# Row sums taken from the second product, five of ten row pairs made on chip instead of four, and their blocks placed by three engines

## The chip, the cores and the metric

One Trainium2 chip, one core. The metric is the device time of one execution in microseconds (us), as the median of several runs. Times inside the execution come from one profiled execution. The engines are TensorE (PE, with its weight loads shown apart as PEld), VectorE (DVE), ScalarE (ACT), GpSimd (POOL) and SyncE (SP), which here only issues transfers.

## The reference

`x` is 5120 x 64, `adj` is 5120 x 5120, all float32. Two layers follow each other, each closed by a residual and a layer norm:

```
# layer 0
e   = x + par * (diag * x) @ W          # users and items with their own par, diag, W
h   = adj @ (adj.T @ e)
out = layernorm(h) * ln_gamma + ln_beta + x
x   = layernorm(x + out)
# layer 1
u_intra = tanh([x, t] @ W1 + b1) @ W2 + b2
XB      = x @ B.T
u_comm  = adj @ XB - adj.sum(axis=1, keepdims=True) * XB
x       = layernorm(x + u_intra + u_comm)
```

So `adj` is used three times: as `adj.T @ e` (first product), as `adj @ y` with `y = adj.T @ e` (second product) and as `adj @ XB` (third product). The last also needs the sum of each row of `adj`.

## The kernel before, in words

**Layout.** The columns of `adj` are cut into 20 panels of 256 (two halves of 128). For the second and third product a panel lies with its columns on the partitions: five *pieces* of 128 x 2048 (1 MiB each, one for each chunk `c` of 1024 rows), in `ring`, which has four slots, so four panels. For the first product the same panel has to lie with its rows on the partitions: ten *pairs* of 128 x 1024 (0.5 MiB each), in `scratch`. The ten pairs of a panel come in two ways, by the tables `MADE` and `LOADED`:

- *loaded*: six pairs are read a second time from HBM, from a copy laid out for it (`adj_rows`), into four buffers (`BUFFERS`).
- *made*: four pairs come from the pieces that are in `ring` already. DVE turns all 32 x 32 blocks of a pair in place (`turn_blocks`, one instruction), then the 16 groups of blocks are carried to their transposed quadrants by copies of 32 x 256: eight by ACT (`ACT_BLOCKS`), eight by POOL (`POOL_BLOCKS`). Two buffers each for the turned blocks and for the made pairs (`MADE_BUFFERS`).

**Pass 1** goes over the 20 panels. On PE each panel `u` is a fixed sequence (`TAKEN`): ten times the first product of a pair (`first_of_pair`, 4 matmuls, shown as 8 records), and between them the ten parts of the second product of panel `u - 1` (`second_product`, shown as 4 records), after `sum_y` has put the halves of `y` together. Between the two, ACT carries `y` out of PSUM (`copy_yt`, `copy_y`).

**Row sums.** DVE sums each of the ten pairs of each panel along its columns (`sum_pair`, in the order of `TAKEN`), into `sums_part`; behind pass 1 one reduction folds these into `rowsum`. A pair's buffer is free only when PE has used it and DVE has summed it (`rows_used`, `rows_summed`; `made_used`, `made_summed`).

**Transfers.** SP issues everything in one order written out by hand (`round_of_loads`): for a panel `u` its row pairs, and behind each of the first five one piece of panel `u + 1` (`PIECE_ORDER`: chunks 0, 2, 4, 1, 3). Row pair `i` waits until pair `i - 4` is used and summed. So before, the sixth pair of a panel comes last, behind all pieces.

**Between the passes** the accumulated `h` is turned chunk by chunk (`BATCHES`: the first is one tile of 128, the second three, then whole chunks of four), and DVE does the layer norms (`inverse_deviations`, `normalise`), PE turns the result and multiplies it by `B`.

**Pass 2** is the third product: the last four panels are still in `ring`, the other 16 are loaded again. POOL multiplies `XB` by `rowsum` beside it.

Of the kernel before, what the change touches and what calls it, by code (L numbers as in the profile page):

```python
# [32 lines left out]
P = 128  # L33
D = 64
# [32 lines left out]
MADE = [(0, 0), (0, 2), (2, 0), (2, 2)]  # L67
# [6 lines left out]
TAKEN = [("loaded", 0), ("made", 0), ("loaded", 1), ("loaded", 2), ("made", 1),  # L74
         ("loaded", 3), ("made", 2), ("loaded", 4), ("loaded", 5), ("made", 3)]
# [8 lines left out]
ACT_BLOCKS = [(q, r) for q, r in BLOCKS if q ^ r >= 2]  # L84
POOL_BLOCKS = [(q, r) for q, r in BLOCKS if q ^ r < 2]
# [7 lines left out]
def gnn_kernel(nc, adj, adj_rows, x, matrices, columns, lines, out):  # L93
    with ExitStack() as ctx:
# [13 lines left out]
        sums_part = sb("sums_part", [P, PANELS * GROUPS * HALVES])  # L108
# [108 lines left out]
        def sum_column(c, t, h):  # L217
            return (c * TILES + t) * HALVES + h

        def panel_sums(k, u, c, t, h, count):  # L220

            at = u * GROUPS * HALVES + sum_column(c, t, h)
            return sums_part[:, bass.ds(k * (SLOTS * GROUPS * HALVES) + at, count)]

# [15 lines left out]
        rows_summed = sem("rows_summed")  # L240
# [18 lines left out]
        rowsum_ready = sem("rowsum_ready")  # L259
        ht_copied = sem("ht_copied")  # L260
# [29 lines left out]
        def _(sp):  # L290
# [57 lines left out]
        def _(pool):  # L348
# [7 lines left out]

            def twice_x_and_beta(part):
# [35 lines left out]
            pool.wait_ge(rowsum_ready, 1)  # L393
# [24 lines left out]
        def _(act):  # L418
# [100 lines left out]
        def _(dve):  # L519
            nc.vector.memset(zeros[:, :], 0.0)  # L520
            nc.vector.memset(eps_sb[:, :], EPS).then_inc(zeros_ready, 1)
# [27 lines left out]
            def turn_blocks(k, n):  # L549
# [6 lines left out]
                if not isinstance(k, int) or k > 0 or n >= MADE_BUFFERS:  # L556
                    dve.wait_ge(act_placed, made_count(k, 0, n) + (1 - MADE_BUFFERS))
# [9 lines left out]
            def round_of_sums(k, last=False):  # L567
                for u in range(SLOTS):
                    for kind, m in TAKEN:
                        if kind == "loaded":  # L570
                            dve.wait_ge(rows_landed[(u * LOADS + m) % BUFFERS], rows_landings(k, u, m))
                            sum_pair(k, u, *LOADED[m], loaded_pair(u * LOADS + m)).then_inc(rows_summed, 1)
                        else:
                            n = u * MADES + m
                            dve.wait_ge(act_placed, made_count(k, u, m) + 1)
                            dve.wait_ge(pool_placed, made_count(k, u, m) + 1)
# [319 lines left out]
```

## Time and profile before

| what | value |
|---|---|
| median of 3 runs | 667.39 us (666.83 to 668.2) |
| profiled execution, its own time | 667.17 us |
| its span, from first to last instruction | 665.4 us |
| busy share of the span | PE 89%, DVE 58%, ACT 45%, POOL 43% |
| HBM read | 253.35 MB |
| mean rate over the span | 383 GB/s |

The profiled execution is 0.22 us below the median; 1.8 us of its time lie outside the span. A busy share is a mean over stages with different limits, and matmuls are pipelined, so that a busy PE is not PE at its peak. Which engine sets the time has to be read stage by stage, from who waits for whom.

### The profile page before, as it was taken

Reading aid. Unit: us, or ns where it says so; the run is one execution under the profiler, and the core shown is the slowest. Engines: PE = TensorE matmul, PEld = TensorE weight load, DVE = VectorE, ACT = ScalarE, POOL = GpSimd, SP = SyncE. Lnnn points to the kernel's source line nnn. Section 1 sums busy time; section 2 is a strip of 40 time slices with the busy share of each in tenths; the row PEclk is TensorE's granted clock in tenths of the full one; section 3 lists DMA queues with packets and bytes.
Section 4 is the critical chain, followed back from the end, with each engine's and each line's share of the span. In section 5 each row is a group of like instructions: output and inputs, shape, how many; then the busy total and the mean of one; then the engine's idle time right before and its main releaser. Section 6 shows DMA issues by size and latency. Waiting matters only on the chain.

```text
span 665.4 us, 10990 instructions
## 1 busy us (share of the span) xinstructions
PE 592.7 (89%) x3485; PEld 261.6 (39%) x3485; DVE 388.4 (58%) x597; ACT 301.2 (45%) x739; POOL 288.8 (43%) x687
## 2 busy tenths in 40 slices
PE   5468998888998888988888988999999999999874
PEld 5234444444444444444444444434342233333221
DVE  3677797787887787887777978456750000000017
ACT  2556766667766667766567656421122200000001
POOL 0556888656755656656557656200000000002404
PEclk9779999999999999999999999999999999999998
DMA  8999999999999999999999996039999979999992
GB/s 317 419 418 416 415 418 414 416 416 416 414 419 417 417 417 417 416 418 418 418 417 416 417 417 270 32 133 424 420 420 422 393 295 423 422 421 422 420 423 92
DMA packets 44527, 255.05 MB, mean 383 GB/s; under 512 B 4944, under 2 KB 5328, under 8 KB 21328
## 3 DMA queue, kind: packets, MB, share of 16 engines
q1 hardware_dynamic: 44496, 254.68, 93.5%
q8 instruction: 14, 0.23, 0.1%
q14 instruction: 17, 0.14, 0.1%
HBM read 253.35 MB, written 1.31 MB: 383 GB/s over the span
## 4 chain that ended last, share of the span: by engine, by line
PE 54%; DMA 39%; SPq 4%; ACT 1%; issue 1%; DVE 1%
DMA scratch<-in_adj_rows 35%; PE acc L773 20%; PE acc L713 12%; PE bank_a L685 8%; PE bank_v L685 8%; DMA ring<-in_adj 4%; SPq L298 3%; PE bank_y L722 2%; PE acc L826 1%; PE bank_y L659 1%; PE bank_v L652 1%; PE bank_v L815 1%; PE bank_y L815 1%; ACT e_ht L512 1%; ACT e_ht L493 0%
## 5 line engine op out<-in xcount | busy, mean ns | idle before, releaser
L376 POOL COPY scratch<-scratch 32x256 f32<-32x256 f32 x640 | 252.9, 395 | 155.0 <-DVE scratch L559 113.9
L563 DVE TENSOR_REDUCE sums_part<-scratch 128x1024 f32 (+1 forms) x200 | 234.7, 1207 | 81.3 <-DMA scratch<-in_adj_rows 81.2
L437 ACT COPY scratch<-scratch 32x256 f32<-32x256 f32 x640 | 257.6, 402 | 49.4 <-DVE scratch L559 36.8
L713 PE MATMUL acc<-ring,y_sb 128*64 128x512 f32 x800 | 202.4, 595 | 0.4 <-ACT y_sb L450 0.4
L773 PE MATMUL acc<-ring,scratch 128*64 128x512 f32 x800 | 177.6, 594 | 4.6 <-DMA ring<-in_adj 3.9
L685 PE MATMUL bank_v<-scratch,e_ht 128*64 128x256 f32 x800 | 109.7, 399 | 29.1 <-DMA scratch<-in_adj_rows 28.8
L685 PE MATMUL bank_a<-scratch,e_ht 128*64 128x256 f32 x800 | 106.2, 387 | 16.8 <-DMA scratch<-in_adj_rows 16.6
L773 PEld LDWEIGHTS acc<-ring,scratch 128*64 128x64 f32 x800 | 57.6, 137 | 116.1 <-issue 106.5
L559 DVE STREAM_TRANSPOSE scratch<-ring 128x1024 f32<-128x1024 f32 x80 | 98.7, 1234 | 0.0
L685 PEld LDWEIGHTS bank_v<-scratch,e_ht 128*64 128x64 f32 x800 | 56.7, 142 | 101.0 <-DMA scratch<-in_adj_rows 47.8
L685 PEld LDWEIGHTS bank_a<-scratch,e_ht 128*64 128x64 f32 x800 | 55.5, 138 | 89.0 <-DMA scratch<-in_adj_rows 39.2
L638 DVE TENSOR_TENSOR xrow<-bank_a,xrow 128x512 f32<-128x512 f32 x2 | 1.4, 692 | 151.2 <-PE bank_a L652 151.2
L389 POOL COPY scratch<-scratch 128x128 f32 x12 | 3.5, 295 | 185.4 <-PE acc L773 185.4
L713 PEld LDWEIGHTS acc<-ring,y_sb 128*64 128x64 f32 x800 | 57.3, 137 | 40.4 <-issue 15.1
L512 ACT ACTIVATE e_ht<-acc,columns_sb 128x512 f32<-128x512 f32 x5 | 3.4, 687 | 119.8 <-PE acc L773 119.8
L445 ACT COPY yt_sb<-bank_a 128x256 f32<-128x256 f32 x10 | 3.7, 373 | 37.9 <-PE bank_a L685 37.9
L445 ACT COPY yt_sb<-bank_v 128x256 f32<-128x256 f32 x10 | 3.7, 373 | 36.7 <-PE bank_v L685 36.7
L477 ACT ACTIVATE scratch<-scratch,eps_sb 128x8 f32<-128x8 f32 (+2 forms) x17 | 5.1, 300 | 28.3 <-DVE scratch L595 28.2
L591 DVE BATCH_NORM_STATS2 scratch<-bank_a 128x6 f32<-128x64 f32 x40 | 5.9, 217 | 20.4 <-PE bank_a L652 20.4
L408 POOL TENSOR_TENSOR xrow<-xrow,scratch 128x512 f32<-128x512 f32 x4 | 4.2, 1050 | 28.3 <-DVE scratch L595 28.3
L450 ACT COPY y_sb<-bank_y 128x128 f32<-128x128 f32 x20 | 5.3, 266 | 24.3 <-PE bank_y L722 24.3
L722 PEld LDWEIGHTS bank_y<-stacked,yt_sb 128*128 128x128 f32 x80 | 10.4, 190 | 8.1 <-issue 8.1
(68 smaller groups left out, 196.4 us busy)
## 6 DMA issues: line engine op xcount, KB each, us to landing
ring<-in_adj SPq DMA_DIRECT2D x180, 1024.0 KB, 12.9
scratch<-in_adj_rows SPq DMA_DIRECT2D x120, 512.0 KB, 11.0
xrow<-in_x SPq DMA_DIRECT2D x1, 1280.0 KB, 5.6
out_rows<-xrow SPq DMA_DIRECT2D x5, 256.0 KB, 2.0
columns_sb<-in_columns SPq DMA_DIRECT2D x1, 181.5 KB, 5.5
matrices_sb<-in_matrices SPq DMA_DIRECT2D x1, 128.0 KB, 5.5
lines_sb<-in_lines SPq DMA_DIRECT2D x1, 66.5 KB, 7.0
```

What stands on the lines that cost most here:

```text
L298: sp.dma_start(ring[:, at:at + PIECE], adj[bass.ds((panel * CHUNKS + c) * P, P), :]).then_inc(landed[slot][c], 16)
L376: last = nc.gpsimd.tensor_copy(quadrant_column(made_pair(n), r, q), quadrant_column(blocks_of(n), q, r))
L437: last = nc.scalar.copy(quadrant_column(made_pair(n), r, q), quadrant_column(blocks_of(n), q, r))
L445: nc.scalar.copy(yt_sb[:, :], yt_ps(parity)).then_inc(yt_copied, 1)
L512: nc.scalar.activation(chunk(e_ht, c), acc[:, c, :], ACT.Identity, bias=b2_sb[:, 0:1]).then_inc(ut_copied, 1)
L559: nc.vector.transpose(blocks_of(n), panel_pair(u, *MADE[v])).then_inc(blocks_turned, 1)
L563: return nc.vector.tensor_reduce(panel_sums(k, u, c, t, 0, 2 * HALVES), pair.rearrange("p (k j) -> p k j", j=HALVES * P), AX.X, ALU.add)
L685: last = pe.matmul(yt_ps(u)[h * D:(h + 1) * D, :], e_tile(c, t + i, h), pair[:, at:at + HALVES * P], start=start and i == 0, stop=stop and ...
L713: last = pe.matmul(acc[h * D:(h + 1) * D, c, :], y_sb[:, f * D:(f + 1) * D], piece(u, c, f, h), start=False, stop=False, skip_group_check= ...
L722: last = pe.matmul(y_ps[:, f * D:(f + 1) * D], yt_sb[:, f * P:(f + 1) * P], stacked[:, :], start=True, stop=True)
L773: last = pe.matmul(acc[h * D:(h + 1) * D, c, :], weights[:, f * D:(f + 1) * D], piece(u, c, f, h), start=(first and f == 0), stop=False, s ...
L815: pe.matmul((bank_y if n % 2 else bank_v)[:, :], w1_sb[h * D:(h + 1) * D, :], e_ht[h * D:(h + 1) * D, c * BANK:(c + 1) * BANK], start=True ...
```

## The change

Three edits that belong together:

1. **Row sums.** DVE's sums of all pairs are dropped, with their semaphores. Instead `y_sb` holds the constant 1 as its last feature, so the second product brings the row sum of `adj` as the last feature of `h`. The true last feature of `y` is subtracted from the other 63 (by `stacked`, the matrix of `sum_y`), which shifts each row of `h` by a constant, and the layer norm takes such a shift out again. Before each batch of layer norms DVE copies the last feature of `h` to `rowsum` and sets it to zero.
2. **Pairs.** Five of ten pairs are made, five loaded; `TAKEN` alternates the two kinds.
3. **Blocks.** DVE, free of the sums, places the four blocks on the diagonal; ACT and POOL place six each.

```diff
-MADE = [(0, 0), (0, 2), (2, 0), (2, 2)]
+MADE = [(0, 0), (0, 2), (2, 0), (2, 2), (4, 0)]
...
-TAKEN = [("loaded", 0), ("made", 0), ("loaded", 1), ("loaded", 2), ("made", 1),
-         ("loaded", 3), ("made", 2), ("loaded", 4), ("loaded", 5), ("made", 3)]
+TAKEN = [("loaded", 0), ("made", 0), ("loaded", 1), ("made", 1), ("loaded", 2),
+         ("made", 2), ("loaded", 3), ("made", 3), ("loaded", 4), ("made", 4)]
...
-ACT_BLOCKS = [(q, r) for q, r in BLOCKS if q ^ r >= 2]
-POOL_BLOCKS = [(q, r) for q, r in BLOCKS if q ^ r < 2]
+DVE_BLOCKS = [(q, r) for q, r in BLOCKS if q == r]
+ACT_BLOCKS = [(q, r) for q, r in BLOCKS if q ^ r == 2] + [(0, 3), (3, 0)]
+POOL_BLOCKS = [(q, r) for q, r in BLOCKS if q ^ r == 1] + [(1, 2), (2, 1)]
...
                     sp.wait_ge(rows_used, pair + (1 - BUFFERS))
-                    sp.wait_ge(rows_summed, pair + (1 - BUFFERS))
...
+            pool.wait_ge(ident_ready, 3)
+            nc.gpsimd.tensor_tensor(stacked[:, 0:D - 1], stacked[:, 0:D - 1],
+                                    stacked[:, D - 1:D].to_broadcast([P, D - 1]), ALU.subtract).then_inc(ident_ready, 1)
...
-                nc.scalar.copy(y_sb[:, :], y_ps).then_inc(y_copied, 1)
+                nc.scalar.copy(features(y_sb[:, :]), features(y_ps)).then_inc(y_copied, 1)
...
+            nc.vector.memset(y_sb[:, :], 1.0)
...
-            def sum_pair(k, u, c, t, pair):
-
-                return nc.vector.tensor_reduce(panel_sums(k, u, c, t, 0, 2 * HALVES),
-                                               pair.rearrange("p (k j) -> p k j", j=HALVES * P),
-                                               AX.X, ALU.add)
...
+            def place(k, n):
+
+                dve.wait_ge(blocks_turned, made_count(k, 0, n) + 1)
+                if not isinstance(k, int) or k > 0 or n >= MADE_BUFFERS:
+                    dve.wait_ge(made_used, made_count(k, 0, n) + (1 - MADE_BUFFERS))
+                for q, r in DVE_BLOCKS:
+                    last = nc.vector.tensor_copy(quadrant_column(made_pair(n), r, q),
+                                                 quadrant_column(blocks_of(n), q, r))
+                last.then_inc(dve_placed, 1)
+
+            def round_of_made(k, last=False):
+                for n in range(SLOTS * MADES):
+                    place(k, n)
+                    if not last or n + MADE_BUFFERS < SLOTS * MADES:
+                        turn_blocks(k, n + MADE_BUFFERS)
...
                 dve.wait_ge(h_turned, max(b, 1))
+                nc.vector.tensor_copy(rowsum[:, c * ROWS8 + t0 * HALVES:c * ROWS8 + t1 * HALVES],
+                                      last_feature(h_rows)).then_inc(rowsum_ready, 1)
+                dve.wait_ge(rowsum_ready, b + 1)
+                nc.vector.memset(last_feature(h_rows), 0.0).then_inc(rowsum_cleared, 1)
+                dve.wait_ge(rowsum_cleared, b + 1)
                 inverse_deviations(h_rows, 2 * b, tiles)
...
-            nc.vector.tensor_reduce(rowsum[:, :], sums_part[:, :].rearrange("p (n k) -> p k n", n=PANELS),
-                                    AX.X, ALU.add).then_inc(rowsum_ready, 1)
...
+                    pe.wait_ge(dve_placed, made_count(k, u, m) + 1)
                     pe.wait_ge(act_placed, made_count(k, u, m) + 1)
                     pe.wait_ge(pool_placed, made_count(k, u, m) + 1)
```

On DVE, in the body of the loop of pass 1 (second panel of a round; REGISTER_ALU rows only compute a count to wait for), the kernel before has these rows:

```order
L563 TENSOR_REDUCE sums_part<-scratch 128x4
L559 STREAM_TRANSPOSE scratch<-ring 128x1024 [waits pool_placed,act_placed,landed_1_2]
L563 ISA [waits rows_landed_3]
L563 TENSOR_REDUCE sums_part<-scratch 128x4
L571 REGISTER_ALU
L563 ISA [waits rows_landed_0]
L563 TENSOR_REDUCE sums_part<-scratch 128x4
L575 REGISTER_ALU
L563 ISA [waits pool_placed,act_placed]
L563 TENSOR_REDUCE sums_part<-scratch 128x4
```

and the changed kernel these at the same place:

```order
L571 COPY scratch<-scratch 32x8x32 [waits made_used,blocks_turned]
L571 COPY scratch<-scratch 32x8x32 x3
L563 STREAM_TRANSPOSE scratch<-ring 128x1024 [waits act_placed,pool_placed,dve_placed,landed_1_2]
L567 REGISTER_ALU
L571 COPY scratch<-scratch 32x8x32 [waits made_used,blocks_turned]
L571 COPY scratch<-scratch 32x8x32 x3
L563 STREAM_TRANSPOSE scratch<-ring 128x1024 [waits act_placed,pool_placed,dve_placed,landed_1_4]
```

The ten sums of a panel are gone, each with its wait for a landing; four copies of 32 x 256 stand ahead of each transpose, and they wait for PE's use of the made pair two before.

On PE, in the same loop, the kernel before takes pairs in this order from the sixth pair of a panel on (L685 is a first product, with what it waits for; L713 a part of the second product):

```order
L685 MATMUL bank_a<-scratch,e_ht 64x256 [waits rows_landed_1]
L685 MATMUL bank_a<-scratch,e_ht 64x256 x3
L713 MATMUL acc<-ring,y_sb 64x512 [waits landed_2_1]
L713 MATMUL acc<-ring,y_sb 64x512
L685 MATMUL bank_a<-scratch,e_ht 64x256 [waits pool_placed,act_placed]
L685 MATMUL bank_a<-scratch,e_ht 64x256 x3
L713 MATMUL acc<-ring,y_sb 64x512 x2
L685 MATMUL bank_a<-scratch,e_ht 64x256 [waits rows_landed_2]
L685 MATMUL bank_a<-scratch,e_ht 64x256 x3
L713 MATMUL acc<-ring,y_sb 64x512 [waits landed_2_2]
L713 MATMUL acc<-ring,y_sb 64x512
L685 MATMUL bank_a<-scratch,e_ht 64x256 [waits rows_landed_3]
```

and the changed kernel, from the sixth pair on as well (L686 and L715 are the same two lines):

```order
L686 MATMUL bank_a<-scratch,e_ht 64x256 [waits pool_placed,act_placed,dve_placed]
L686 MATMUL bank_a<-scratch,e_ht 64x256 x3
L715 MATMUL acc<-ring,y_sb 64x512 [waits landed_2_1]
L715 MATMUL acc<-ring,y_sb 64x512
L686 MATMUL bank_a<-scratch,e_ht 64x256 [waits rows_landed_2]
L686 MATMUL bank_a<-scratch,e_ht 64x256 x3
L715 MATMUL acc<-ring,y_sb 64x512 x2
L686 MATMUL bank_a<-scratch,e_ht 64x256 [waits pool_placed,act_placed,dve_placed]
L686 MATMUL bank_a<-scratch,e_ht 64x256 x3
L715 MATMUL acc<-ring,y_sb 64x512 [waits landed_2_2]
L715 MATMUL acc<-ring,y_sb 64x512
L686 MATMUL bank_a<-scratch,e_ht 64x256 [waits rows_landed_3]
```

The number and size of the matmuls stay; every second first product is now one of a made pair, and two loaded pairs no longer follow each other.

On DVE behind pass 1, the first batch of layer norms (one tile: two groups of 64 features) begins in the changed kernel with two rows that were not there:

```order
L620 COPY rowsum<-bank_a 128x2 [waits h_turned,x2_step]
L623 MEMSET bank_a 128x2 [waits rowsum_ready]
L591 BN_STATS scratch<-bank_a 128x6 [waits rowsum_cleared]
L591 BN_STATS scratch<-bank_a 128x6
L595 BN_AGGR scratch<-scratch 128x2 [waits stats_ready]
```

Before, the first `BN_STATS` waited for `h_turned` itself; the copy and the clearing now stand ahead of it, one behind the other.

## Rows read from the trace of the kernel before

**Rows 1.** Page, the span in 40 equal slices: rate of the transfers.

```profile
GB/s 317 419 418 416 415 418 414 416 416 416 414 419 417 417 417 417 416 418 418 418 417 416 417 417 270 32 133 424 420 420 422 393 295 423 422 421 422 420 423 92
```

**Rows 2.** Busy time by engine from 104 to 406 us (columns in the first row).

```profile
core 0: us, PE busy (x) PEld busy (x) DVE busy (x) ACT busy (x) POOL busy (x), PEclk, DMA share, GB/s
104.00:406.00 302.00, 274.11 (x1858) 132.33 (x1854) 242.33 (x210) 202.75 (x510) 193.19 (x485) 1.00 1.02 417
```

**Rows 3.** Chain that ended last, in order of time: start, us, what.

```profile
63.26 1.08 PE bank_a L685 x8
...
406.46 1.08 PE bank_v L685 x8
...
410.98 0.86 PE bank_a L685 x8
411.84 0.59 PE bank_y L722 x4
412.43 1.01 PE bank_a L685 x8
...
428.93 0.60 PE bank_y L722 x4
```

**Rows 4.** PE in order of time, one panel: start, us, [idle before <-releaser].

```profile
258.73 1.03 PE L685 MATMUL bank_a<-scratch,e_ht 128*64 128x256 f32 x8
259.59 1.03 PE L713 MATMUL acc<-ring,y_sb 128*64 128x512 f32 x4
...
264.45 1.08 PE L685 MATMUL bank_a<-scratch,e_ht 128*64 128x256 f32 x8 [1.84 <-DMA scratch<-in_adj_rows]
265.36 1.03 PE L713 MATMUL acc<-ring,y_sb 128*64 128x512 f32 x4
```

**Rows 5.** Page, transfers by target: count, KB each, median us from issue to landing.

```profile
ring<-in_adj SPq DMA_DIRECT2D x180, 1024.0 KB, 12.9
scratch<-in_adj_rows SPq DMA_DIRECT2D x120, 512.0 KB, 11.0
```

**Rows 6.** What SP's queue waited for, 104 to 406 us: total, times, longest.

```profile
SPq L306 <- DVE sums_part L563: 188.6, 90, 3.4
```

**Rows 7.** Groups by line: busy us, mean ns of one | idle before.

```profile
L437 ACT COPY scratch<-scratch 32x256 f32<-32x256 f32 x640 | 257.6, 402 | 49.4 <-DVE scratch L559 36.8 <-PE bank_v L685 4.1 <-issue 1.1
L376 POOL COPY scratch<-scratch 32x256 f32<-32x256 f32 x640 | 252.9, 395 | 155.0 <-DVE scratch L559 113.9 <-PE bank_v L685 10.2 <-PE bank_a L685 5.7
L563 DVE TENSOR_REDUCE sums_part<-scratch 128x1024 f32 (+1 forms) x200 | 234.7, 1207 | 81.3 <-DMA scratch<-in_adj_rows 81.2
L559 DVE STREAM_TRANSPOSE scratch<-ring 128x1024 f32<-128x1024 f32 x80 | 98.7, 1234 | 0.0
```

**Rows 8.** POOL and ACT in order of time, one made pair each.

```profile
276.90 3.45 POOL L376 COPY scratch<-scratch 32x256 f32<-32x256 f32 x8 [1.83 <-DVE scratch L559]
276.87 3.30 ACT L437 COPY scratch<-scratch 32x256 f32<-32x256 f32 x8 [0.74 <-DVE scratch L559]
```

**Rows 9.** DVE and PE in order of time, first batch of norms and behind it.

```profile
434.37 0.17 DVE L598 RECIPROCAL scratch<-scratch 128x2 f32<-128x2 f32 x1 [0.36 <-ACT scratch L477]
434.76 0.29 DVE L609 TENSOR_TENSOR scratch<-scratch 128x128 f32<-128x128 f32 x1
437.23 0.29 DVE L609 TENSOR_TENSOR xrow<-xrow,scratch 128x128 f32<-128x128 f32 x1
437.63 0.33 PE L652 MATMUL bank_v<-ident,xrow 128*128 128x128 f32 x1
442.51 0.56 DVE L623 TENSOR_TENSOR scratch<-scratch,lines_sb 128x384 f32<-128x384 f32 x1
```

**Rows 10.** The same view, last batch of norms.

```profile
491.89 0.69 DVE L609 TENSOR_TENSOR xrow<-xrow,scratch 128x512 f32<-128x512 f32 x1
492.62 1.68 DVE L632 TENSOR_REDUCE rowsum<-sums_part 128x40 f32<-128x800 f32 x1
493.73 0.66 PE L652 MATMUL bank_v<-ident,xrow 128*128 128x128 f32 x4
```

More of the change, by code:

```diff
@@ L107, in gnn_kernel @@
         scratch = sb("scratch", [P, (BUFFERS + 2 * MADE_BUFFERS) * PAIR])
-        sums_part = sb("sums_part", [P, PANELS * GROUPS * HALVES])
         rowsum = sb("rowsum", [P, GROUPS * HALVES])
@@ L180, in rows, with features, last_feature @@
             return ap.rearrange("p (k d) -> p k d", d=D)
+        def features(ap):
+            return rows(ap)[:, :, 0:D - 1]
+        def last_feature(ap):
+            return rows(ap)[:, :, D - 1]
         def e_tile(c, t, h):
@@ L215, in made_count @@
             return k * (SLOTS * MADES) + (u * MADES + v)
[L217 to L223, printed above, removed]
         def tanh_part(n):
@@ L239, in gnn_kernel @@
         rows_used = sem("rows_used")
-        rows_summed = sem("rows_summed")
         ident_ready = sem("ident_ready")
@@ L250, in gnn_kernel @@
         blocks_turned = sem("blocks_turned")
+        dve_placed = sem("dve_placed")
         act_placed = sem("act_placed")
@@ L253, in gnn_kernel @@
         made_used = sem("made_used")
-        made_summed = sem("made_summed")
         yt_copied = sem("yt_copied")
@@ L259, in gnn_kernel @@
         rowsum_ready = sem("rowsum_ready")
+        rowsum_cleared = sem("rowsum_cleared")
         ht_copied = sem("ht_copied")
@@ L373, in _ @@
                     pool.wait_ge(made_used, n + 1 - MADE_BUFFERS)
-                    pool.wait_ge(made_summed, n + 1 - MADE_BUFFERS)
                 for q, r in POOL_BLOCKS:
@@ L391, in _ @@
                         xb[:, bass.ds(k * BANK + slot * HALVES * D, HALVES * D)]).then_inc(xb_staged, 1)
-            pool.wait_ge(rowsum_ready, 1)
+            pool.wait_ge(rowsum_ready, len(BATCHES))
             pool.wait_ge(x1_turned, len(BATCHES))
@@ L434, in place @@
                         act.wait_ge(made_used, made_count(k, u, v) + (1 - MADE_BUFFERS))
-                        act.wait_ge(made_summed, made_count(k, u, v) + (1 - MADE_BUFFERS))
                 for q, r in ACT_BLOCKS[first:end]:
@@ L556, in turn_blocks @@
                 if not isinstance(k, int) or k > 0 or n >= MADE_BUFFERS:
+                    dve.wait_ge(dve_placed, made_count(k, 0, n) + (1 - MADE_BUFFERS))
                     dve.wait_ge(act_placed, made_count(k, 0, n) + (1 - MADE_BUFFERS))
@@ L559, in turn_blocks @@
                 nc.vector.transpose(blocks_of(n), panel_pair(u, *MADE[v])).then_inc(blocks_turned, 1)
-            def sum_pair(k, u, c, t, pair):
-                return nc.vector.tensor_reduce(panel_sums(k, u, c, t, 0, 2 * HALVES),
-                                               pair.rearrange("p (k j) -> p k j", j=HALVES * P),
-                                               AX.X, ALU.add)
[L567 to L576, printed above, removed]
-                            sum_pair(k, u, *MADE[m], made_pair(n)).then_inc(made_summed, 1)
-                            if not last or n + MADE_BUFFERS < SLOTS * MADES:
-                                turn_blocks(k, n + MADE_BUFFERS)
@@ L581, in _ @@
+            def round_of_made(k, last=False):
[3 more added lines that the diff above has]
+                        turn_blocks(k, n + MADE_BUFFERS)
             for n in range(MADE_BUFFERS):
                 turn_blocks(0, n)
-            round_of_sums(0)
+            round_of_made(0)
             with dve.Fori(1, ROUNDS - 1) as k:
-                round_of_sums(k)
-            round_of_sums(ROUNDS - 1, last=True)
+                round_of_made(k)
@@ L588, in inverse_deviations @@
+            round_of_made(ROUNDS - 1, last=True)
             def inverse_deviations(src, n, tiles):
@@ L629, in _ @@
                 normalise(x_rows, z, 2 * b + 1, tiles)
-            dve.wait_ge(rows_summed, PANELS * LOADS)
-            dve.wait_ge(made_summed, PANELS * MADES)
-            nc.vector.tensor_reduce(rowsum[:, :], sums_part[:, :].rearrange("p (n k) -> p k n", n=PANELS),
-                                    AX.X, ALU.add).then_inc(rowsum_ready, 1)
             for c in range(CHUNKS):
@@ L664, in _ @@
             pe.wait_ge(x_loaded, 16)
-            pe.wait_ge(ident_ready, 3)
+            pe.wait_ge(ident_ready, 4)
             for c in range(CHUNKS):
```

## The prediction

> **What bounds the kernel now.** I read the page's slices first. From the second slice to the 24th the transfers move 414 to 419 GB/s, around the 26th they stop, then pass 2 runs at about 420 [rows 1]. So pass 1 is a stage of about 400 us in which the transfers never rest, and it is the stage that the change touches. The table by engine confirms it for the middle of that stage: transfer share 1.02 at 417 GB/s, PE's granted clock 1.00, and no other engine's busy time near the length of the window except PE's, 274 of 302 us [rows 2].
>
> A full PE could also be the bound, so I read next whom PE waits for. The chain of waits repeats one piece in every panel: a row pair that lands, then PE's first product of it [rows 3]. In PE's order of time the place is the ninth pair of the panel (the sixth loaded one, issued behind all five pieces): PE stops ahead of it for 1.84 us, released by a transfer [rows 4]. The releases at that place lie at 63.26 us (panel 1) and at 406.46 us (panel 18), 17 panels apart: 343.20 / 17 = **20.19 us for a panel**. The sixth pair is the last load of its panel, so this is the time of 5 x 1 MiB + 6 x 0.5 MiB = 8 MiB [rows 5]. The last panel has no pieces behind it to load; PE runs it from 410.98 to 428.93 us without a wait for a transfer, so **PE alone needs 17.95 us for a panel** [rows 3].
>
> SP's queue mostly waits for DVE's sums, 188.6 us of 302 [rows 6]. That costs nothing: a row pair takes 11.0 us from issue to landing [rows 5], and its own 0.5 MiB at the rate above is 20.19 / 16 = 1.26 us, so some 9.7 us of other transfers lie ahead of each new one.
>
> **Fewer bytes.** Each panel loads one row pair less: 7.5 MiB. At the same rate that is 20.19 x 7.5 / 8 = **18.93 us**, still 0.98 us above PE's 17.95, so I take the transfers to stay the bound. What moves the end of pass 1 is the last load that PE waits for. Before, it is the sixth pair of panel 18, at 406.46. After, it is the fifth pair of that panel; 19 panels (0 to 18) have brought one pair less by then, and one piece (the fifth, chunk 3) now stands behind that pair and not ahead of it, needed only in the next panel: 19 x 0.5 + 1 = 10.5 MiB, or 10.5 / 8 x 20.19 = **26.50 us**. It lands at about 380.0. From there PE's work is the same as before (4.52 us to the panel's end, then 17.95). The next panel's first pair lands one piece and one pair later, 3 x 1.26 = 3.8 us, inside the 4.52.
>
> **The fifth made pair.** ACT makes 8 copies in 3.30 us and POOL in 3.45 us, 0.41 and 0.43 us each from start to start [rows 8]. Six copies are 2.5 and 2.6 us. DVE's copy of 32 x 256 between two places in SBUF is not in the trace. Two-input operations of DVE take 0.29 us for 128 columns and 0.56 for 384 [rows 9]; 256 columns lie halfway, at 0.425 us, if an element takes as long in a copy. If a copy passes two elements at a time, it is the 0.29 of 128 columns. Bounds 0.29 and 0.425; I take 0.36, their middle, as no row is nearer to one. Four copies: 1.2 to 1.7 us. With the transpose, 1.234 us [rows 7], DVE does 2.4 to 2.9 us for a pair, 12 to 14.7 us for a panel, less than the 10 sums and 4 transposes before (10 x 1.207 + 4 x 1.234 = 17.0).
>
> What counts is whether a pair is ready when PE wants it. All three placers of pair n start when PE has used pair n - 2, so they have two intervals, 2 x 18.93 / 5 = 7.6 us. Behind DVE's placing stands the transpose of pair n + 2, which waits until ACT and POOL are done with n, and behind that DVE's placing of n + 1: 2.6 + 1.23 + 1.7 = 5.5 us. ACT's longest case is the second made pair of a panel, with both copies of `y` between: PE has finished `sum_y` 1.45 us behind the panel's start (410.98 to 412.43) [rows 3], ACT's copy and three more blocks, counted as four block copies, end 1.6 us later, at 3.1, and PE comes to that pair behind six steps at 5.0. So about 2 us are spare in each case, and I cost the fifth pair at **nothing**; the cover is PE's and the transfers' own time, and without it a panel would be as long as the chain. PE's new third wait per made pair can cost about 0.05 us: behind a wait the step after a first product starts 0.91 us after it, else 0.86 [rows 4]. That is 0.25 a panel, inside the 0.98.
>
> **The row sums.** Removing DVE's sums, 234.7 us of its busy time [rows 7], gives nothing by itself: nobody on the chain waits for them. The last reduction, 1.68 us, stands behind the last batch [rows 10], off the chain too. Added is, ahead of each batch of norms, a copy and a clearing of a few columns, each behind a wait. In the first batch PE waits at once: DVE's last step ends at 437.52 and PE's turning starts at 437.63 [rows 9]. So this lies on the chain. The nearest row is the reciprocal of 2 columns, 0.17 us, and about 0.03 between dependent steps (434.76 + 0.29 to the next step): 2 x 0.2 = **0.4 us**; at least 0.2 if they overlap, at most 2 x 0.32 = 0.64 if they cost what 128 columns do. In the later batches DVE ends well ahead of PE: in the last, 492.58 against 493.73 [rows 10], 1.15 us to spare.
>
> **Sum**, against the profiled execution's own 667.17: - 26.50 + 0.4 = 641.1. The median of the runs is 0.22 above that execution, so **641.3 us**. Pass 2 does the same work and moves as a whole.
>
> **Rivals.**
>
> *DVE and POOL hold each other up* (slower). They now copy in the same memory at the same moments, released by the same use. If each copy kept the other engine out for its whole time, a pair would need 6 x 0.43 + 4 x d on the two together. With d = 0.29 that is 3.74, or 18.7 us a panel: below 18.93, nothing lost. At d = 0.36 it is 4.02, 20.1 a panel, as long as before; at 0.425, 21.4: 19 x 1.2 + 3.5 (the last panel, then 21.4 and not 17.95) + 0.4 = 27 us more, about **694**. Break-even is thus near d = 0.357, since the last panel grows too; between 0.30 and 0.35 the time is 645 to 666. For it: the common release. Against it: POOL's copy is at 395 ns beside DVE's sums and transposes [rows 7], so working beside DVE alone does not slow it; the trace has no DVE copy beside it. The Trainium skill (SBUF — State Buffer, Who interferes with whom) states such an exclusion, for the whole instruction, between GpSimd and a DVE copy in its two-port mode; by that rule the time is that of this rival, 641 to 694 with d between its bounds, and no row here shows it. By the Trainium skill (VectorE: DVE Perf Modes, The TRN2 errata) such a copy is (58 + 256 / 2) / 0.96 = 0.19 us, an estimate from the page, by which a pair's 6 x 0.43 + 4 x 0.19 = 3.4 us would be hidden and the sum stays.
>
> *PE or the made pairs set the pace by a little*: if each made pair came 0.3 us late, a panel would be 17.95 + 1.5 = 19.45, 19 x 0.52 = 10 us lost, 651. For it: only 0.98 us of PE's time is left. Against: the 2 us spare above.
>
> *The bytes saved bring nothing*: SP now releases a pair on PE's use alone, and if the queue ran dry for 1.26 / 5 = 0.25 us at each issue, the time would stay about 667. Against: the 9.7 us queued ahead.
>
> **Chances.** Full saving 0.68 (640 to 643.5); a little late 0.08 (644 to 653); DVE and POOL in part 0.09 (645 to 666); no change 0.04; DVE and POOL slower 0.11 (669 to 694). 0.2% (1.3 us) is about what a measurement of this kernel can tell from no change. Faster 0.85, same 0.04, slower 0.11. The range 639.5 to 656 takes the first two and the nearer half of the third, 0.81; the likeliest case alone is 640 to 643.5, from the transition's 0.2 to 0.64 and a few tenths for PE's waits and for the rate.
>
> **What would show it.** Waits of PE for row pairs 18.9 us apart, at 417 GB/s and share 1.02; POOL's copies still near 395 ns; the last awaited pair near 380; third product from about 414.3 (440.2 before). Wrong would show as PE waiting for ACT's, POOL's or DVE's copies, as POOL copies of well over 395 ns or gaps between them, or as a rate below 414.

## The result, and the profile after

The changed kernel takes **640.7 us** (median of 4 runs, 640.1 to 641.6), the kernel before 667.11 us beside it (4 runs, 666.72 to 668.2): ratio 0.9603, 95% interval 0.9586 to 0.9619, so 26.4 us less. Its profiled execution took 640.1 us, its span 638.3 us. HBM read falls from 253.35 to 242.87 MB, which is 20 x 0.5 MiB.

The page of the changed kernel, the rate in 40 slices (one slice is 16.0 us here), answers to [rows 1]:

```profile
GB/s 314 422 415 416 417 417 415 418 417 416 415 417 419 417 419 417 416 418 416 417 419 417 418 408 79 1 337 423 421 420 421 289 412 420 421 424 420 421 423 94
```

The level of pass 1 is the same; the stage ends earlier, with 79 GB/s in the 25th slice where it was 270. Busy time by engine in the middle of pass 1, as in [rows 2]:

```profile
core 0: us, PE busy (x) PEld busy (x) DVE busy (x) ACT busy (x) POOL busy (x), PEclk, DMA share, GB/s
104.00:378.00 274.00, 269.20 (x1792) 126.33 (x1790) 199.66 (x365) 184.36 (x465) 173.77 (x436) 1.00 1.02 417
```

The transfers are still full (1.02, 417 GB/s), and PE has moved close behind them: 269.2 of 274 us, 98%, where it was 274.1 of 302, 91%. Who holds PE up is in its waits for the same window (total, times, longest):

```profile
PEld bank_a L686 <- DMA scratch<-in_adj_rows: 28.3, 35, 1.6
PEld bank_v L686 <- DMA scratch<-in_adj_rows: 28.0, 37, 1.2
```

72 waits in 274 us, which is 14.5 panels of five loaded pairs: each loaded pair is awaited once. These are waits of PE's weight loads (PEld), some 56 us in all; its matmuls stand for only 274.0 - 269.2 = 4.8 us. Of the made pairs the same view has 23 waits for DVE's copies, 6.6 us in all and none over 0.3. SP's queue, which waited for DVE's sums [rows 6], now waits for PE's use, and its issues still land late, so the transfers have work queued as in [rows 5]:

```profile
SPq L306 <- PE bank_v L686: 104.2, 38, 3.5
SPq L306 <- PE bank_a L686: 96.2, 35, 3.6
```

```profile
ring<-in_adj SPq DMA_DIRECT2D x180, 1024.0 KB, 15.6
scratch<-in_adj_rows SPq DMA_DIRECT2D x100, 512.0 KB, 13.7
```

The chain that ended last, in order of time, answers to [rows 3] (the first line is panel 1, the second and third panel 18, the fourth the start of panel 19, the fifth its `sum_y`, the last the third product):

```profile
58.02 1.08 PE bank_a L686 x8
...
366.73 13.35 DMA scratch<-in_adj_rows
380.12 1.08 PE bank_v L686 x8
...
384.64 0.86 PE bank_a L686 x8
...
402.60 0.60 PE bank_y L724 x4
...
414.23 8.58 PE acc L775 x40
```

The last awaited loads of panels 1 and 18 are used at 58.02 and 380.12: 322.10 / 17 = **18.95 us a panel** (20.19 before). In the kernel before the chain reached the third product here:

```profile
440.40 8.58 PE acc L773 x40
```

So 26.17 us are gained ahead of pass 2. From there to the end of the span the kernel before took 225.0 us and this one 224.1; in the eleven other kernels below, with the same work in pass 2, it is 224.2 to 225.5.

The groups that answer to [rows 7] (busy us, mean ns of one | idle before):

```profile
L379 POOL COPY scratch<-scratch 32x256 f32<-32x256 f32 x600 | 239.6, 399 | 142.6 <-PE bank_v L686 52.2
L439 ACT COPY scratch<-scratch 32x256 f32<-32x256 f32 x600 | 241.4, 402 | 77.7 <-PE bank_v L686 32.4
L563 DVE STREAM_TRANSPOSE scratch<-ring 128x1024 f32<-128x1024 f32 x100 | 124.4, 1245 | 89.4 <-ACT scratch L439 54.0
L571 DVE COPY scratch<-scratch 32x256 f32<-32x256 f32 x400 | 165.4, 413 | 6.0 <-PE bank_a L686 1.2
```

POOL's copy takes 399 ns where it took 395. DVE's copy, the form that no row of before had, takes 413 ns in the mean. In order of time, DVE's two made pairs around 240 us:

```profile
238.80 1.25 DVE L563 STREAM_TRANSPOSE scratch<-ring 128x1024 f32<-128x1024 f32 x1
239.97 1.75 DVE L571 COPY scratch<-scratch 32x256 f32<-32x256 f32 x4
241.81 1.25 DVE L563 STREAM_TRANSPOSE scratch<-ring 128x1024 f32<-128x1024 f32 x1
```

One pair is 3.01 us of DVE, from transpose to transpose.

The first batch of norms, as in [rows 9], DVE and PE of the changed kernel together (the copy of the last feature, its clearing, the norms; first and last line are PE's turning of `h` and of the result):

```profile
406.26 0.65 PE L653 MATMUL bank_a<-ident,e_ht 128*128 128x128 f32 x4
...
407.03 0.16 DVE L620 COPY rowsum<-bank_a 128x2 f32<-128x2 f32 x1 [11.36 <-PE bank_a L653]
407.26 0.06 DVE L623 MEMSET bank_a<- 128x2 f32 x1
407.35 0.36 DVE L591 BATCH_NORM_STATS2 scratch<-bank_a 128x6 f32<-128x64 f32 x2
...
411.46 0.33 PE L653 MATMUL bank_v<-ident,xrow 128*128 128x128 f32 x1
```

From turning `h` to turning the result are 5.20 us. Before it was 437.63 - 432.60 = 5.03, the latter by this row of the kernel before:

```profile
432.60 0.66 PE L652 MATMUL bank_a<-ident,e_ht 128*128 128x128 f32 x4
```

### The profile page after: what moved, and what is told of

Same layout as the page of the kernel before. It is cut to its first block, busy times and chain, and to the rows that moved or that the text cites. A ratio compares the mean times of both kernels' runs of the same rounds, so it can differ in the third digit from the quotient of the medians.

```text
span 638.3 us, 11064 instructions
## 1 busy us (share of the span) xinstructions
PE 593.0 (93%) x3485; PEld 258.6 (41%) x3485; DVE 346.6 (54%) x829; ACT 285.0 (45%) x699; POOL 275.7 (43%) x648
## 3 DMA queue, kind: packets, MB, share of 16 engines
q1 hardware_dynamic: 41616, 244.20, 93.3%
HBM read 242.87 MB, written 1.31 MB: 383 GB/s over the span
## 4 chain that ended last, share of the span: by engine, by line
DMA 48%; PE 44%; SPq 4%; ACT 1%; DVE 1%; issue 1%; DVEq 0%
DMA scratch<-in_adj_rows 43%; PE acc L775 20%; PE acc L715 9%; PE bank_a L686 5%; DMA ring<-in_adj 4%; PE bank_v L686 4%; SPq L298 3%; PE acc L828 2%; PE bank_y L660 1%; PE bank_v L653 1%; PE bank_y L817 1%; PE bank_v L817 1%; ACT e_ht L514 1%; ACT e_ht L495 0%; PE bank_a L653 0%
## 5 line engine op out<-in xcount | busy, mean ns | idle before, releaser
L379 POOL COPY scratch<-scratch 32x256 f32<-32x256 f32 x600 | 239.6, 399 | 142.6 <-PE bank_v L686 52.2
L439 ACT COPY scratch<-scratch 32x256 f32<-32x256 f32 x600 | 241.4, 402 | 77.7 <-PE bank_v L686 32.4
L715 PE MATMUL acc<-ring,y_sb 128*64 128x512 f32 x800 | 201.7, 593 | 0.4 <-ACT y_sb L452 0.4
L563 DVE STREAM_TRANSPOSE scratch<-ring 128x1024 f32<-128x1024 f32 x100 | 124.4, 1245 | 89.4 <-ACT scratch L439 54.0
L571 DVE COPY scratch<-scratch 32x256 f32<-32x256 f32 x400 | 165.4, 413 | 6.0 <-PE bank_a L686 1.2
L686 PE MATMUL bank_v<-scratch,e_ht 128*64 128x256 f32 x800 | 106.1, 389 | 13.4 <-DMA scratch<-in_adj_rows 11.6
L686 PE MATMUL bank_a<-scratch,e_ht 128*64 128x256 f32 x800 | 106.2, 387 | 5.7 <-DMA scratch<-in_adj_rows 4.0
L686 PEld LDWEIGHTS bank_v<-scratch,e_ht 128*64 128x64 f32 x800 | 54.5, 138 | 86.6 <-DMA scratch<-in_adj_rows 41.2
L686 PEld LDWEIGHTS bank_a<-scratch,e_ht 128*64 128x64 f32 x800 | 54.2, 137 | 80.9 <-DMA scratch<-in_adj_rows 36.4
L715 PEld LDWEIGHTS acc<-ring,y_sb 128*64 128x64 f32 x800 | 57.2, 137 | 40.1 <-issue 14.8
L452 ACT COPY y_sb<-bank_y 128x126 f32<-128x126 f32 x20 | 5.3, 263 | 32.8 <-PE bank_y L724 32.8
L724 PE MATMUL bank_y<-stacked,yt_sb 128*128 128x64 f32 x80 | 13.6, 294 | 0.0
L828 PE MATMUL acc<-scratch,columns_sb 128*64 128x512 f32 x20 | 10.3, 618 | 1.5 <-ACT scratch L507 1.5
## 6 DMA issues: line engine op xcount, KB each, us to landing
ring<-in_adj SPq DMA_DIRECT2D x180, 1024.0 KB, 15.6
scratch<-in_adj_rows SPq DMA_DIRECT2D x100, 512.0 KB, 13.7
```

The costliest lines, as they stand in the source:

```text
L379: last = nc.gpsimd.tensor_copy(quadrant_column(made_pair(n), r, q), quadrant_column(blocks_of(n), q, r))
L439: last = nc.scalar.copy(quadrant_column(made_pair(n), r, q), quadrant_column(blocks_of(n), q, r))
L563: nc.vector.transpose(blocks_of(n), panel_pair(u, *MADE[v])).then_inc(blocks_turned, 1)
L571: last = nc.vector.tensor_copy(quadrant_column(made_pair(n), r, q), quadrant_column(blocks_of(n), q, r))
L686: last = pe.matmul(yt_ps(u)[h * D:(h + 1) * D, :], e_tile(c, t + i, h), pair[:, at:at + HALVES * P], start=start and i == 0, stop=stop and ...
L715: last = pe.matmul(acc[h * D:(h + 1) * D, c, :], y_sb[:, f * D:(f + 1) * D], piece(u, c, f, h), start=False, stop=False, skip_group_check= ...
```

## The experiments

**Which edit carries the gain.** Four kernels beside the same runs of the kernel before (667.17 us, 19 runs). The first keeps the pairs, their order and the blocks of before, and takes only the row sums from the second product:

```diff
-MADE = [(0, 0), (0, 2), (2, 0), (2, 2), (4, 0)]
+MADE = [(0, 0), (0, 2), (2, 0), (2, 2)]
...
-DVE_BLOCKS = [(q, r) for q, r in BLOCKS if q == r]
...
+ACT_BLOCKS = [(q, r) for q, r in BLOCKS if q ^ r >= 2]
+POOL_BLOCKS = [(q, r) for q, r in BLOCKS if q ^ r < 2]
```

> Row sums come from the second product and DVE's sums are gone, but four pairs are made, six loaded, in the order of before, and ACT and POOL place eight blocks each (DVE none). Theory (pass 1 lasts as long as its bytes): same bytes as before, so 667.1 plus the 0.2 us of the copy and clearing, 666 to 668.5. Rival (the loads were held back by DVE's sums, for which SP's queue waited 188.6 of 302 us): clearly faster, 641 to 660.

Measured: 667.63 us, ratio 1.0006 (0.9995 to 1.0017). Taking 200 sums off DVE is worth nothing.

The second is the kernel before, sums and all, with only the pairs changed:

```diff
-MADE = [(0, 0), (0, 2), (2, 0), (2, 2)]
+MADE = [(0, 0), (0, 2), (2, 0), (2, 2), (4, 0)]
...
+TAKEN = [("loaded", 0), ("made", 0), ("loaded", 1), ("made", 1), ("loaded", 2),
+         ("made", 2), ("loaded", 3), ("made", 3), ("loaded", 4), ("made", 4)]
```

> The other part alone: five pairs made, five loaded, alternating, in the kernel before, which keeps DVE's sums of all ten pairs and their waits, and ACT and POOL with eight blocks each. Theory: the bytes of the changed kernel, so its time, 640 to 642, if DVE's 10 x 1.207 + 5 x 1.245 = 18.3 us a panel fit into 18.93. Rival (the sums hold the loads back, or DVE's order becomes the pace): 648 to 667.

Measured: 641.6 us, ratio 0.9636 (0.9603 to 0.967). This edit alone brings the gain. The sums stay off the path with five transposes beside them: 10 x 1.207 + 5 x 1.235 = 18.2 us of DVE in a panel of 18.95.

The third is the changed kernel without DVE's copies: ACT and POOL place eight blocks each, as before.

```diff
-DVE_BLOCKS = [(q, r) for q, r in BLOCKS if q == r]
-ACT_BLOCKS = [(q, r) for q, r in BLOCKS if q ^ r == 2] + [(0, 3), (3, 0)]
-POOL_BLOCKS = [(q, r) for q, r in BLOCKS if q ^ r == 1] + [(1, 2), (2, 1)]
+ACT_BLOCKS = [(q, r) for q, r in BLOCKS if q ^ r >= 2]
+POOL_BLOCKS = [(q, r) for q, r in BLOCKS if q ^ r < 2]
```

> The changed kernel with the blocks placed by two engines again, eight by ACT and eight by POOL; DVE only turns. Theory: POOL needs 5 x 3.45 = 17.3 us a panel and the chain from PE's use to the next made pair 3.45 + 1.25 + 1 us of 7.6, so it stays hidden: 640 to 642. Rival (the third placer is needed for five pairs in 18.93 us): made pairs come late, 648 or more. Rival (DVE and POOL exclude each other in the changed kernel and cost it something): faster than 639.5.

Measured: 641.44 us, ratio 0.9614 (0.9598 to 0.963), as the changed kernel. With five made pairs the third placer brings nothing that can be told in the time. It is felt for a while all the same: from 70 to 104 us, where POOL also makes additions, PE is busy 28.01 of 34 us without the third placer and 33.58 with it (columns as above):

```profile
70.00:104.00 34.00, 28.01 (x184) 14.18 (x180) 8.72 (x7) 26.49 (x67) 30.91 (x65) 1.00 1.02 417
```

```profile
70.00:104.00 34.00, 33.58 (x226) 15.92 (x224) 31.84 (x46) 22.33 (x57) 29.85 (x62) 1.00 1.02 417
```

PE makes this up, as it needs less for a panel (17.96 us) than the transfers, and from 253 us on the chain runs over transfers again.

The fourth gives the changed kernel its bytes back, as a transfer of 0.5 MiB a panel that nobody reads:

```diff
+                    if ahead:
+                        if u > 0 or not isinstance(k, int) or k > 0:
+                            sp.wait_ge(unused_landed, k * (16 * SLOTS) + 16 * u)
+                        sp.dma_start(unused[:, :], adj_rows[0:P, :]).then_inc(unused_landed, 16)
```

> The changed kernel with one more transfer of 0.5 MiB in each of the first 19 panels, into a buffer that nobody reads, behind the fifth piece; all else as changed. Theory: 18 or 19 x 1.26 = 22.7 to 24 us more on pass 1, so 663 to 665. Rival (the saving comes from the engines' work and the waits): 641 to 650.

Measured: 665.08 us, ratio 0.9966 (0.9955 to 0.9976): 24.4 us of the 26.4 go back. By the prediction's price 19 x 0.5 MiB are 19 x 20.19 / 16 = 24.0 us. The 2.1 us that are left lie at the end of pass 1, in the order of the last loads. Here the last load on the chain is the first pair of panel 19:

```profile
408.18 1.08 PE bank_a L692 x8
```

The kernel before started that panel at 410.98 [rows 3], 2.80 us later: the load that it awaited last was a pair with 4.52 us of panel 18 still to do behind it. So the gain is bytes and the place of the last ones, and no other edit has a share that shows.

**Do DVE and POOL hold each other up?** The changed kernel has DVE's copy at 413 ns. Put into the rival's sum (6 x 0.43 + 4 x 0.41 = 4.2 us a pair, 21.1 a panel) this would leave no gain, but the 413 ns may hold waiting already, and the rival's `d` is the copy by itself. With the least in the trace, 237 ns, the rival's sum is 3.5 us a pair, 17.6 a panel, and would be hidden. So the result alone does not decide, and I raised the load on the two. First DVE seven blocks, POOL seven, ACT two, with five made pairs:

```diff
+DVE_BLOCKS = BLOCKS[0:7]
+ACT_BLOCKS = BLOCKS[14:16]
+POOL_BLOCKS = BLOCKS[7:14]
+BLOCKS_BEFORE_Y = 1
```

> The changed kernel with the 16 block copies dealt out as DVE 7, POOL 7, ACT 2. Exclusion (a DVE copy takes 0.24 us by itself, and waits while a POOL copy runs and the other way round): 7 x 0.43 + 7 x 0.24 = 4.7 us on the two together for a pair of which 3.79 are there, so 23.4 us a panel and 725 to 745 in all, with PE waiting for POOL's or DVE's copies. No exclusion, DVE's copy 0.24: 640 to 643. No exclusion, DVE's copy 0.42 by itself: 7 x 0.42 + 1.25 = 4.2 us a pair, 21 us a panel, 680 to 690.

Measured: 675.41 us, ratio 1.0122 (1.0099 to 1.0145). Its DVE and then its POOL in order of time:

```profile
241.07 2.85 DVE L571 COPY scratch<-scratch 32x256 f32<-32x256 f32 x7
244.01 1.25 DVE L563 STREAM_TRANSPOSE scratch<-ring 128x1024 f32<-128x1024 f32 x1
245.18 2.85 DVE L571 COPY scratch<-scratch 32x256 f32<-32x256 f32 x7
```

```profile
241.21 3.00 POOL L379 COPY scratch<-scratch 32x256 f32<-32x256 f32 x7 [1.11 <-DVE scratch L563]
```

Seven copies of POOL take 3.00 us, 0.43 each from start to start, as without DVE's copies [rows 8]; DVE's seven run at the same time in 2.85. They overlap; they don't add up. DVE's own order, 4.11 us a pair or 20.6 a panel, has become the bound, which gives 640.7 + 19 x (20.6 - 18.95) + (20.6 - 17.96) = 674.7 us. The time is far below exclusion's 725 and above a free copy's 643; it is nearest to that of a copy which takes 0.42 us by itself, and this the next run rules out.

Then the same seven on DVE, with the other seven on ACT and two on POOL:

```diff
+DVE_BLOCKS = BLOCKS[0:7]
+ACT_BLOCKS = BLOCKS[7:14]
+POOL_BLOCKS = BLOCKS[14:16]
```

> The same number of DVE copies, but ACT 7 and POOL 2. Exclusion: 7 x 0.24 + 2 x 0.43 = 2.5 us on DVE and POOL together, DVE 7 x 0.24 + 1.25 = 2.9 to 3.3 us a pair, inside 3.79: 640 to 642, and most DVE copies near 240 ns in the trace. DVE's copy 0.42 by itself: 680 to 690 as in the run with POOL 7.

Measured: 641.82 us, ratio 0.9618 (0.9599 to 0.9638). DVE's copies (minimum/median/maximum in ns) in this kernel, and in the one ahead of it:

```profile
L571 DVE COPY scratch<-scratch x700: 237/284/1105, 21.7 to 397.8; 32x256 f32<-32x256 f32 x175
```

```profile
L571 DVE COPY scratch<-scratch x700: 237/422/1039, 20.4 to 431.1; 32x256 f32<-32x256 f32 x175
```

With less of POOL beside it the same copy is at 284 ns in the median, 237 at the least. It is POOL that stretches DVE's copy, not the copy's form.

Whether the length of POOL's instruction sets that of DVE's copy was tried by halving POOL's instructions: in the changed kernel each of POOL's copies is cut in two of 32 x 128.

```diff
                 for q, r in POOL_BLOCKS:
+                    for part in range(0, 8, 8 // 2):
+                        at = slice(part, part + 8 // 2)
+                        last = nc.gpsimd.tensor_copy(quadrant_column(made_pair(n), r, q)[:, at, :],
+                                                     quadrant_column(blocks_of(n), q, r)[:, at, :])
```

> The kernel after with each of POOL's six copies of a made pair cut into two halves of 32 x 128 (twelve copies a pair); nothing else differs. It asks what sets the length of DVE's copy beside POOL's, 0.42 us where 0.24 is its length alone. Theory A, DVE's copy is let in once for each copy of POOL: with POOL's copies half as long (estimate 0.2 to 0.26 us from start to start) the median of DVE's copies falls to 0.24 to 0.30 us. Rival B, the two share the rate of the memory or the port, element by element: the median stays at 0.38 to 0.43 us whatever the length of POOL's copy, and only copies that meet no work of POOL are at 0.24. The time of the kernel is 640 to 642 us by both, since POOL's 12 x 0.26 = 3.1 us a pair is still below the 3.79 of a fifth of a panel.

Measured: 644.5 us (2 runs), ratio 0.9658 (0.963 to 0.9686), 3 us above the expectation. A half copy of POOL costs 288 ns and not the 200 to 260 of the estimate, and POOL then works 236.9 of 266 us; but from 216 us on the chain runs over transfers again, so whether the 3 us come from POOL is not shown. The disputed number is in these rows (DVE's copy in the changed kernel and in this one, then POOL's here):

```profile
L571 DVE COPY scratch<-scratch x400: 237/423/1348, 20.0 to 395.2; 32x256 f32<-32x256 f32 x134
```

```profile
L573 DVE COPY scratch<-scratch x400: 237/293/369, 20.4 to 398.3; 32x256 f32<-32x256 f32 x134
```

```profile
L381 POOL COPY scratch<-scratch x1200: 281/288/406, 19.5 to 400.7; 32x128 f32<-32x128 f32 x172
```

DVE's median falls from 423 to 293 ns, as theory A has it: the shorter POOL's instruction, the shorter the wait. A shared rate by elements (B) would have left it at 0.38 to 0.43. That DVE's copy takes just as long as POOL's can't be read from this run, since 293 ns is also close to the 284 with little of POOL. Nor does POOL pay nothing here: its copies reach 406 ns, where the median is 288.

**Six made pairs.** If bytes are the whole gain, a sixth made pair should bring more, until PE is full. The order is l m l m m l m m l m, and the last pair issues the two pieces left. First with DVE 7, ACT 7, POOL 2:

```diff
+MADE = [(0, 0), (0, 2), (2, 0), (2, 2), (4, 0), (4, 2)]
+TAKEN = [("loaded", 0), ("made", 0), ("loaded", 1), ("made", 1), ("made", 2),
+         ("loaded", 2), ("made", 3), ("made", 4), ("loaded", 3), ("made", 5)]
...
+DVE_BLOCKS = BLOCKS[0:7]
+ACT_BLOCKS = BLOCKS[7:14]
+POOL_BLOCKS = BLOCKS[14:16]
...
+                        for c in ahead[m:m + 1] if m < LOADS - 1 else ahead[m:]:
```

> Six of ten pairs made, four loaded (7 MiB a panel, 17.67 us of transfers), blocks DVE 7, ACT 7, POOL 2, order l m l m m l m m l m. Theory: PE's 17.95 and its waits, about 18.2 us a panel, become the bound in place of 18.93; the first panels start as before, so the gain is less than 19 x 0.7: 630 to 637. Exclusion adds: 2.9 us of DVE a pair against 3.0 to be had, so made pairs may come late by a little: up to 645.

Measured: 711.2 us, ratio 1.0662 (1.0644 to 1.068), a plain miss. DVE in order of time:

```profile
201.41 1.25 DVE L563 STREAM_TRANSPOSE scratch<-ring 128x1024 f32<-128x1024 f32 x1
208.91 2.07 DVE L571 COPY scratch<-scratch 32x256 f32<-32x256 f32 x7 [6.25 <-issue]
...
240.62 2.32 DVE L571 COPY scratch<-scratch 32x256 f32<-32x256 f32 x7
243.03 1.25 DVE L563 STREAM_TRANSPOSE scratch<-ring 128x1024 f32<-128x1024 f32 x1
244.20 2.32 DVE L571 COPY scratch<-scratch 32x256 f32<-32x256 f32 x7
...
299.93 2.06 DVE L571 COPY scratch<-scratch 32x256 f32<-32x256 f32 x7 [5.44 <-issue]
```

I had priced a pair at 7 x 0.24 and a transpose, 2.9 us. It takes 244.20 - 240.62 = 3.58, as copies start 0.33 us apart: 21.5 us a panel, one pair right behind the other. And between two rounds of its loop (four panels) DVE stands for about 6 us and waits for no engine or transfer that the profile shows. In each of these two stops (202.66 to 208.91 and 294.49 to 299.93 us) the instruction queue moves two packets (four in the 84 us from 210 to 294), here in the first:

```profile
q14 instruction: 2, 0.02, 0.6%
```

So DVE may stand for the fetching of its loop; no run shows it. The two stops are 91.0 us apart, 22.8 a panel, which gives 640.7 + 19 x (22.8 - 18.95) + (22.8 - 17.96) = 719; 711.2 was measured.

With the block counts of the changed kernel (DVE four, ACT six, POOL six, though not the same blocks) and nothing else different:

```diff
-DVE_BLOCKS = BLOCKS[0:7]
-ACT_BLOCKS = BLOCKS[7:14]
-POOL_BLOCKS = BLOCKS[14:16]
+DVE_BLOCKS = BLOCKS[0:4]
+ACT_BLOCKS = BLOCKS[4:10]
+POOL_BLOCKS = BLOCKS[10:16]
```

> The same six made pairs with the blocks dealt out as in the changed kernel, DVE 4, ACT 6, POOL 6. Exclusion: 6 x 0.43 + 4 x 0.24 = 3.5 us a pair, 21.2 us a panel: 690 to 705, slower than the kernel before. No exclusion: POOL 2.6 us a pair of 3.0, PE's pace of 18.2 us: 630 to 640.

Measured: **633.77 us** (633.42 to 634.11), ratio 0.9498 (0.9479 to 0.9517), clear of the changed kernel's interval: about 7 us below it. Its middle of pass 1:

```profile
104.00:370.00 266.00, 266.00 (x1833) 133.74 (x1831) 236.26 (x441) 221.77 (x558) 220.91 (x531) 1.00 0.99 401
```

PE is busy in the whole window and the transfers fall to 401 GB/s: PE is now the bound there. Exclusion would have made this kernel slower than the one before (690 to 705), so it is ruled out here once more. With PE full, a seventh made pair should have little left to win (not tried).

The same six pairs placed by ACT and POOL alone, eight each:

```diff
-DVE_BLOCKS = BLOCKS[0:4]
-ACT_BLOCKS = BLOCKS[4:10]
-POOL_BLOCKS = BLOCKS[10:16]
+ACT_BLOCKS = [(q, r) for q, r in BLOCKS if q ^ r >= 2]
+POOL_BLOCKS = [(q, r) for q, r in BLOCKS if q ^ r < 2]
```

> Six of ten pairs made, placed by ACT and POOL alone, eight blocks each; the order of pairs and transfers is that of six made pairs with three placers (633.8 us). Theory: the third placer, worth nothing with five made pairs, is what six need: POOL needs 6 x 3.45 = 20.7 us a panel and ACT 6 x 3.30 and its copies of y, some 20.8, against PE's 17.96. The panel then takes about 20.9, 19 x (20.9 - 18.95) + 2.9 = 40 us more than the changed kernel: 670 to 690 us, with PE waiting for ACT's and POOL's copies. Rival: the bytes alone count, and the copies hide behind two panels' slack: 630 to 640 us.

Measured: 694.11 us (2 runs), ratio 1.0401 (1.0371 to 1.0431), 4 us above the theory's range and on its side. PE's matmuls wait for both placers, 21.4 us for POOL and 9.5 for ACT from 104 to 370 us (total, times, longest):

```profile
PE bank_a L672 <- POOL scratch L377: 11.5, 9, 1.6
PE bank_v L672 <- POOL scratch L377: 9.9, 8, 1.6
PE bank_a L672 <- ACT scratch L437: 5.6, 4, 2.6
PE bank_v L672 <- ACT scratch L437: 3.9, 4, 1.3
```

So the third placer, worth nothing with five pairs, is worth 60 us with six.

At last, to see whether the stop of DVE in the kernel with 7, 7 and 2 blocks belongs to the length of its loop, six, seven and three:

```diff
+DVE_BLOCKS = BLOCKS[0:6]
+ACT_BLOCKS = BLOCKS[6:13]
+POOL_BLOCKS = BLOCKS[13:16]
```

> Six of ten pairs made, six blocks by DVE, seven by ACT, three by POOL (seven, seven and two gave 711.2 us, four, six and six 633.8). Theory: DVE's own work sets the pace: 6 x 0.33 + 1.26 = 3.24 us a pair, 19.4 a panel, by which the time would be 640.7 + 19 x 0.5 + 1.5 = 652 us; and the stop of DVE of about 6 us at each turn of its loop of four panels, seen with seven copies, belongs to the number of instructions in that loop (192 there and 168 here, 160 with seven copies and five pairs, where it was absent), so that it is gone or shorter: 645 to 660 us. Rival: the stop comes with six made pairs and DVE as the bound, whatever their number: 6 us in every fourth panel, 670 to 690 us.

Measured: 677.83 us (2 runs), ratio 1.0157 (1.0105 to 1.0209). The time is in the rival's range, but not for its reason: no stop of DVE of over 2 us is left between 60 and 420 us. A pair takes 3.42 us from transpose to transpose and not 3.24, because three of DVE's six copies now meet a copy of POOL:

```profile
198.82 1.25 DVE L563 STREAM_TRANSPOSE scratch<-ring 128x1024 f32<-128x1024 f32 x1
199.99 2.16 DVE L571 COPY scratch<-scratch 32x256 f32<-32x256 f32 x6
202.24 1.25 DVE L563 STREAM_TRANSPOSE scratch<-ring 128x1024 f32<-128x1024 f32 x1
```

6 x 3.42 = 20.5 us a panel give 640.7 + 19 x 1.55 + 2.5 = 673; some 5 us are not accounted for. That the stop depends on the loop's length (192 copies and transposes with it, 168 without) fits, but was not shown beyond these two. The expectation's step that failed is the price of a copy, taken over from seven copies with two of POOL beside them.

## Why the prediction was right, and where not

Forecast 641.3 us, measured 640.7, by its likeliest case: the transfers bound pass 1, and fewer bytes shorten it. That the numbers come so close is in part luck: on the chain, 26.17 us were gained ahead of pass 2 and 26.10 forecast, because two small misses nearly cancel. By its own steps:

- **What bounds.** The transfers did before, and do after: all 72 loaded pairs in the window are awaited. Putting the bytes back takes 24.4 us of the gain away, and neither the row sums nor the third placer has a part in it that shows.
- **Fewer bytes.** Forecast 18.93 us a panel, the last awaited load at 380.0, 26.50 us earlier; measured 18.95, 380.12, and 406.46 - 380.12 = 26.34. Counting to the last awaited load, with the piece that changes its place, and not 20 panels times a saving, is what made this term fit.
- **The fifth made pair at nothing.** So it was: where PE stands in the window it is for transfers, its 23 waits for DVE's copies are of 0.3 us at most, and a kernel with DVE's copies and one without them take the same time. But **DVE's copy was mis-sized**: bounds 0.29 and 0.425 us, taken 0.36. With little of POOL beside it the copy takes 0.237 at the least and 0.284 in the median, both below the lower bound, and in this kernel 0.413 in the mean, near the upper. A pair takes DVE 3.01 us, over the 2.4 to 2.9 of the text, 15 us of a panel of 18.95; the cover was wide enough for that.
- **The row sums: the term of the sum that was mis-sized.** Forecast 0.4 us on the chain, at least 0.2; measured 5.20 - 5.03 = 0.17, below even the least. The copy takes 0.16 us as priced, but the clearing 0.06, and from the copy's start to the norms' first step are 0.32 us. The other 0.15 come back in the steps behind: 0.11 of it where DVE waits for ACT ahead of its second reciprocal, 0.47 us before and 0.36 now. Before, ACT was still copying `h` there (436.03 to 436.62 us), so part of the delay by the two new rows is hidden behind that copy, which the sum did not see.
- **The rival of DVE and POOL was built on a wrong sum.** It let the two add up (6 x 0.43 + 4 x d) and broke even at d = 0.357. For the changed kernel this did no harm: with the copy's own 0.237 to 0.284 us the sum is 3.5 to 3.7 us a pair, 17.6 to 18.6 a panel, and hidden, so that the result does not speak against it. The kernels with more load do (675.41 us where the sum asked for 725 or more, 633.77 where it asked for 690 or more). That the copies would meet was right: DVE's copy is at 423 ns in the median where it is at 284 with little of POOL. But the wait is nearly all DVE's and runs beside POOL's work, so a pair costs the longer of the two and not their sum. The Trainium skill (SBUF — State Buffer, Who interferes with whom) states that between GpSimd and a DVE copy in its two-port mode the one that issues first holds the ports for its whole instruction and fully blocks the other. DVE's rows agree, POOL's mostly don't: at 0.43 us from start to start it stays as it was, with DVE copying all the while, though single copies of it reach 542 ns and its mean goes from 395 to 399.
- **The other rivals.** Made pairs that come late would have shown as panels of 19.45 us; they are 18.95. A dry queue shows nowhere: SP's issues land 13.7 and 15.6 us later, with 417 GB/s throughout.

The profiled execution gains a further 0.9 us in pass 2, whose work is the same. The sum did not hold it. The other kernels spread over 224.2 to 225.5 us in that stretch, the one with the bytes of before and the row sums alone at 224.3, so nothing shows that it comes from the change.

## What to carry to other kernels

When a stage is bound by bytes, find the last load that the chain waits for, count what is ahead of it before and after, and price that at the stage's own rate; helpers that were freed on the way are worth nothing until the next bound needs them. Look at once for that bound: here a sixth made pair brought 7 us more, and only with the third placer. Two engines that get in each other's way have to be priced by who waits: as a sum if both do, or as one longer row if only one does.

## What the runs showed of the hardware

- A copy of 32 x 256 float32 in SBUF takes DVE 237 ns at the least and 284 in the median with little of POOL beside it, and 423 beside POOL's copies of the same shape, whose median is 393; with POOL's copies at 288 ns it takes 293. Seven copies of each run side by side in 2.85 and 3.00 us. DVE waits for longer work of POOL as well: in eight made pairs between 66 and 97 us, where POOL also makes additions of 128 x 512 of 1.04 and then 1.27 us, DVE's four copies take 2.2 to 2.7 us and not 1.75, and the longest single copy, 1348 ns, is a little over the longer addition.
- DVE's loop stood for 5.4 to 6.3 us between two rounds with 192 copies and transposes in it, and did not with 168; two packets of the instruction queue fall into each stop. Why was not tried.
